# The copy of the attention output moves from ScalarE to VectorE in the twelve middle blocks

### What does this kernel compute?

```python
# x: (32, 56, 56, 64) float32, channels last
x = depthwise_conv3x3(x, kernel with its centre tap set to 0) + x     # 'SAME' padding
xf = x.reshape(B, N, C)                                               # N = 3136, C = 64
f = einsum('bnc,cd->bnd', xf, kernel_f)                               # d = 8
g = einsum('bnc,cd->bnd', xf, kernel_g)
h = einsum('bnc,cd->bnd', xf, kernel_h)
s = einsum('bnd,bmd->bnm', g, f)
beta = softmax(s, axis=-1)
o = einsum('bnm,bmc->bnc', beta, h)
return gamma * o.reshape(B, H, W, C) + x
```

### Which lines change?

ScalarE keeps the copy of block 0 and of the last block. The copies of blocks 1 to 12 go to VectorE, as an instruction in its own order behind the block's last sum. It waits for the same two semaphores, writes the same tile, takes the same row sum along and signals the same semaphore.

```diff
 # ScalarE
                 exponential(u)
-                if a >= 1 and m == 1:
-                    keep_o(a - 1)
+                if a == 1 and m == 1:
+                    keep_o(0)
 # VectorE
+            def keep_o(a):
+                dve.wait_ge(s["pv_done"], (a + 1) * UNITS)
+                after(dve, s["scaled"], a - 1)
+                if first:
+                    dve.tensor_scalar(mem.o[:, a % 2, :], mem.o_of(a)[:, 0:BP], mem.gamma[:, :], None, ALU.mult, ALU.add,
+                                      accum_out=mem.sums[:, ALL + a:ALL + a + 1]).then_inc(s["o_copied"], 1)
+                else:
+                    dve.tensor_scalar(mem.o[:, a % 2, :], mem.o_of(a)[:, 0:BP], mem.gamma[:, :], None, ALU.mult)\
+                        .then_inc(s["o_copied"], 1)
...
             def unit(a, m):
                 add_up(a, m)
+                if m == FULL and 0 < a < LAST:
+                    keep_o(a)
                 B, Q = prepared_in(a), query_in(a)
```

### Where does the old version spend its time?

How to read it: one execution, slowest core, us unless ns; L and a number is a source line. 1 busy time by engine, 2 the same in 40 slices (tenths; PEclk the granted TensorE clock), 3 DMA queues, 4 the chain that set the end, 5 groups by cost and what they waited for, 6 DMA issues and landing times.

```text
span 486.1 us, 7325 instructions; the slowest of 8 cores (481.9 to 486.1 us)
## 1 busy us (share of the span) xinstructions
PE 451.1 (93%) x2414; PEld 151.8 (31%) x2414; DVE 378.1 (78%) x511; ACT 340.6 (70%) x456; POOL 327.2 (67%) x249
## 2 busy tenths in 40 slices
PE   6788787999999999999999999999999999999990
PEld 2444432322333223333233333322322322222330
DVE  6744969999978888798997879776867767776673
ACT  6465655577776777777777777787787777787761
POOL 6834599797995989859798243574666746556751
PEclk9757899799999999999999999999999999999997
DMA  8200000002002020020200201010100101000010
GB/s 225 76 2 1 1 1 0 1 1 49 20 12 58 1 48 20 12 57 3 47 21 10 59 20 32 19 29 20 28 22 10 39 1 30 20 15 34 2 38 26
DMA packets 22976, 13.51 MB, mean 28 GB/s; under 512 B 18170, under 2 KB 22676, under 8 KB 22804
## 3 DMA queue, kind: packets, MB, share of 16 engines
q1 hardware_dynamic: 22932, 12.99, 9.9%
HBM read 6.69 MB, written 3.30 MB: 21 GB/s over the span
## 4 chain that ended last, share of the span: by engine, by line
PE 66%; DVE 17%; issue 7%; ACT 5%; DMA 2%; SPq 1%; POOL 0%; DVEq 0%; ACTq 0%; POOLq 0%
PE turn_ps L586 42%; PE s_ps L559 13%; DVE acc_ps L981 8%; ACT p L716 2%; PE turn_ps L599 2%; PE turn_ps L581 2%; PE acc_ps L489 2%; DVE stack L870 2%; DVE y L857 1%; PE turn_ps L489 1%; DMA x<-in_x 1%; PE turn_ps L526 1%; ACT tap_out L738 1%; PE turn_ps L342 1%; DVE acc_ps L921 1%
## 5 line engine op out<-in xcount | busy, mean ns | idle before, releaser
L716 ACT ACTIVATE p<-s_ps 128x896 f32<-128x896 f32 x336 | 292.7, 918 | 98.0 <-PE s_ps L559 97.2
L586 PE MATMUL turn_ps<-p,h 128*64 128x448 f32 x1344 | 297.5, 560 | 0.0
L981 DVE TENSOR_TENSOR acc_ps<-acc_ps,p 128x896 f32<-128x896 f32 x202 | 221.8, 1098 | 42.3 <-ACT p L716 31.3
L1118 POOL TENSOR_TENSOR acc_pool<-acc_pool,p 128x896 f32<-128x896 f32 x57 | 119.3, 2093 | 49.2 <-ACT p L716 48.3
L586 PEld LDWEIGHTS turn_ps<-p,h 128*64 128x64 f32 x1344 | 80.8, 137 | 130.4 <-issue 128.0
L559 PE MATMUL s_ps<-fg 51*128 51x448 bf16 x672 | 100.7, 361 | 6.4 <-ACT p L716 3.7
L1103 POOL TENSOR_TENSOR y<-y,tap_out 128x448 f32<-128x448 f32 x70 | 89.2, 1274 | 25.9 <-ACT tap_out L738 20.1
L559 PEld LDWEIGHTS s_ps<-fg 51*128 51x128 bf16 x672 | 24.6, 93 | 125.5 <-ACT p L716 81.0
L1118 POOL TENSOR_TENSOR acc_pool<-p 128x896 f32<-128x896 f32 x13 | 29.0, 2230 | 36.6 <-ACT p L716 36.6
L1098 POOL TENSOR_SCALAR tap_out<-x,taps 128x448 f32<-128x448 f32 x56 | 45.6, 814 | 0.0
L1125 POOL TENSOR_TENSOR scaled<-o,rden 128x448 f32<-128x448 f32 x13 | 14.9, 1143 | 26.0 <-DMA rden<-rden_hop 26.0
(11 more groups left out here) (97 smaller groups left out, 247.7 us busy)
## 6 DMA issues: line engine op xcount, KB each, us to landing
rden<-rden_hop SPq DMA_DIRECT2D x26, 112.0 KB, 2.8
out<-out_block SPq DMA_DIRECT2D x13, 224.0 KB, 1.9
x<-in_x SPq DMA_DIRECT2D x1, 1682.0 KB, 10.4
x<-in_x SPq DMA_DIRECT2D x6, 232.0 KB, 5.3
fg<-stack SPq DMA_TRANSPOSE x52, 2.4
den_hop<-den SPq DMA_DIRECT2D x26, 1.8 KB
x<-in_x SPq DMA_DIRECT2D x1, 290.0 KB, 3.3
out<-out_block SPq DMA_DIRECT2D x2, 112.0 KB, 1.7
```

The source lines that it names most:

```text
L586: mm = pe.matmul(mem.o_of(a)[ch, 0:BP], mem.h[:, q, m, ch], mem.p[:, (a * FULL + m) % SLOTS, i, :], start=(m == 0), stop=False)
L716: act.activation(mem.p[:, n % SLOTS, :, :], mem.s_ps[:, u % 2, :, 0:BP], ACT.Exp)\
L981: dve.tensor_tensor(to, before, tile, ALU.add).then_inc(s["dve_sums"], 1)
L1118: pool.tensor_tensor(mem.acc_pool[:, :, :], before, tile, ALU.add).then_inc(s["pool_sums"], 1)
```

### How long did it take before?

| | |
|---|---|
| median of 3 runs | 487.64 us (487.54 to 488.25) |
| the profiled execution's own time | 487.97 us |
| its span on the slowest core (481.9 to 486.1 us over the eight) | 486.1 us |
| TensorE busy | 451.1 us (93%) |
| VectorE busy | 378.1 us (78%) |
| ScalarE busy | 340.6 us (70%) |
| GpSimd busy | 327.2 us (67%) |
| chain that ended last | TensorE 66%, VectorE 17%, issue 7%, ScalarE 5% |

### Faster or slower?

New time over old: 0.9915, so faster.

The changed kernel takes 484.39 us, the median of 6 runs, against 487.99 us for the kernel before; the ratio is 0.9915 with a 95% interval of 0.9894 to 0.9936.

What follows compares the result with a forecast made beforehand. TensorE was taken to set the pace where the change acts. From 487.64 us, less 1.8 us late gain, plus 2.1 us early loss, came about 487.9 us; allowing for partly absorbed delays it said 487.7 us, range 485.6 to 490.0.

Steps and rivals of the forecast that it cites:

- TensorE sets the pace: In the seven middle blocks TensorE is busy 28.3 to 29.0 of every 29 us, so savings count only where it waits.
- ScalarE's copy is what it waits for: Copy between two pairs of exponentials; TensorE pays in the next scores, 3.7 us in ten waits, none over 0.4 us.
- VectorE's price: Copy behind the joined sum: 0.61 us, with the accumulator read an estimated 0.75 us, without a new wait.
- The size of the late gain: Six late block ends: 0.4 us at every second end and 0.2 us at the others, 1.8 us gained.
- The failed step: Early half, blocks 2 to 7: 3 x 0.1 us at projections plus 3 x 0.6 us at denominators, 2.1 us lost.
- Most of VectorE's 0.75 us would pass through to the denominators' product: Early half: denominators wait for the feature split behind VectorE's sums, some 0.6 us lost three times.
- At even ends the projection would wait for the copy: Early half: projections of the next features wait for the copy; no gain, perhaps 0.1 us lost, three times.
- The rival that came true: VectorE absorbs the early copy too, TensorE's exponential waits go at all twelve ends, 484.5 us; chance of faster 0.34.

Runs made afterwards that it cites:

- the first comparison: The changed kernel, with the copies of blocks 1 to 12 on VectorE, timed in six executions against the kernel before: 484.39 against 487.99 us, ratio 0.9915.

### Why the prediction missed

The kernel works through 14 blocks of queries, 0 to 13. TensorE makes scores, ScalarE takes their exponentials, TensorE multiplies these with the values. The late half is blocks 8 to 13; in the early half, blocks 2 to 7, TensorE also projects new features, which VectorE splits before the product for the denominators. The projection waits for the copy of the output.

**The main cause.** ScalarE's copy stood between two exponentials whose scores TensorE had already made, and TensorE could not make the next scores before the second of them. The copy with its wait pushed that exponential from 0.81 to 1.76 us behind the first, over a slack of 0.35 us, and TensorE lost 0.60 us behind every even block's end. Behind an odd end, where the copy falls between two pairs of units, it lost 0.17 us. Taken away at twelve ends this is 4.6 us, of which VectorE, now in charge of the copy, gives back 1.4 us in the early half. In means over the cores, blocks 2 to 13 fell from 351.91 to 348.62 us. With an idle copy of the same length and wait put back on ScalarE, while VectorE kept the real one, they stood at 351.72 us, each late block within 0.02 us of before. That run shows the cause.

**What was right.** That TensorE sets the pace, that a saving counts only where it waits, that ScalarE's copy is what it waits for, and that the late half gains with nothing lost there: with the change at the six late ends alone, blocks 8 to 13 took 167.76 us, as with the whole change. VectorE's price was right as well, estimated at 0.75 us for copy and read; it measured 0.68 + 0.08 us. In the late half nothing waits for the copy: even a second copy on VectorE left blocks 8 to 13 at 167.76 us.

**The size of the late gain was too small.** It was put at 0.4 and 0.2 us in turn, 1.8 us for six ends; it measured 0.60 and 0.17 us, 2.3 us. It was taken from TensorE's waits for exponentials, ten of them, 3.7 us, none over 0.4 us. But only five of these are the copy's, 0.43 us each behind even ends; the other five, 1.5 us, are in the changed kernel too. And the hold-up also stretches the score products themselves, which no wait shows. The distance from one group of weighted products to the next, 1.99 us before and 1.38 us after, has it all.

**The failed step: the early half would lose 2.1 us.** It gained 0.96 us in the mean of the cores (181.82 to 180.86 us), and 0.64 us with the change at the early ends alone. Two terms were wrong, 1.8 us and 0.3 us of loss.

- *Most of VectorE's 0.75 us would pass through to the denominators' product at three ends, 0.6 us each.* TensorE's wait for the split had been seen on one core, 0.48 us in block 2 and 0.15 us in block 6, and was taken for the rule. On all eight cores before, blocks 3 to 7 hold that wait once; in the other 39 cases the split is done in time. It comes only where VectorE is late at the odd end before. In the changed kernel that was so in 10 of 24 places (block 2 on six cores, block 4 on one, block 6 on three), and these blocks took 0.2 to 1.6 us more than the 30.41 or 30.03 us of the other 14, where VectorE had worked off the copy before the split could begin. That is 1.0 us a core, of which 0.3 us was there before: 0.7 us lost, and not 1.8. Against it stands the 0.17 us gained at each of the three odd ends, 0.5 us, which the prediction had counted for the late half alone.
- *At even ends the projection would wait for the copy, so that nothing is gained.* VectorE's join of the sums, which the copy follows, had been read at 213.75 us at the end of block 4, 2.9 us behind the last weighted product. That was not unusual before: 2.3 to 3.2 us on the eight cores. But in the changed kernel it began 2.07 to 2.29 us behind on five of the eight, and on time, 1.7 to 2.1 us behind at an even end, the copy is ready for the projection. Core 6 of the changed kernel, on time at the end of block 4:

```profile
210.64 1.02 PE L581 MATMUL turn_ps<-p_left,h 128*128 128x448 f32 x2
...
212.71 1.09 DVE L955 TENSOR_TENSOR total<-acc_ps,acc_pool 128x896 f32<-128x896 f32 x1
...
213.72 0.68 DVE L991 TENSOR_SCALAR_CACHE_REDUCE o<-turn_ps,gamma 128x448 f32<-128x448 f32 x1
...
214.63 1.22 PE L489 MATMUL turn_ps<-w,y 128*128 128x160 f32 x8
```

and core 1, late at the same place:

```profile
205.49 1.02 PE L581 MATMUL turn_ps<-p_left,h 128*128 128x448 f32 x2
...
208.51 1.09 DVE L955 TENSOR_TENSOR total<-acc_ps,acc_pool 128x896 f32<-128x896 f32 x1
...
209.52 0.68 DVE L991 TENSOR_SCALAR_CACHE_REDUCE o<-turn_ps,gamma 128x448 f32<-128x448 f32 x1
...
210.25 1.22 PE L489 MATMUL turn_ps<-w,y 128*128 128x160 f32 x8 [0.70 <-DVE o L991]
```

The join comes 2.07 us behind the product in the one and 3.02 us in the other. On time the whole 0.60 us is gained; late, the wait is paid for it, 0.70 us here and at most 1.00 us. In the profiled execution of the changed kernel 9 of 24 such ends waited, 5.3 us over the eight cores, 0.7 us a core. So the term exists, but in a third of the cases, and the three even ends gained 1.9 us a core less this 0.7 us, in place of losing 0.3.

**The rival that came true** was the forecast's own: VectorE absorbs the copy in the early half too, with 484.5 us as its time. The number fits better than its reason does, since VectorE does not absorb all of it (1.4 us comes back) and the savings at the ends are larger than they were put.

**What stays open.** The blocks account for 3.3 us of the 3.6 us between the medians, and the interval allows 3.1 to 5.2 us. The spans of the cores agree with the blocks: in the mean of all executions they fell from 482.1 to 479.1 us, and the slowest core's from 484.9 to 482.2 us. What is left has two possible places, and no run tells them apart. The opening, up to the end of block 1, scatters in all kernels between 116.1 and 118.7 us (means of the cores, one profiled execution each) and not with what was changed. And the time outside the slowest core's span was 3.4 us in the 25 executions of the kernel before beside the runs, against 1.9 us in the changed kernel and its variants; in the profiled execution of the kernel before it was 1.9 us too (487.97 less 486.1), and for the others of the first comparison the spans are not on record. This part explains why the kernel with the idle copy on ScalarE was timed 1.2 us faster than before with blocks and slowest span as before. What makes it longer no run shows.

### What carries over to other kernels?

Price an instruction that stands in front of a bottleneck's feeder by the distance between the feeder's instructions less the slack of the place, since work and wait in the same place add before the slack is taken off: here 0.27 us and 0.08 us alone, and 0.60 us together. Measure the loss from one fixed instruction of the busy engine to the next in a disturbed and an undisturbed place, and not by the idle time in a wait's row. Before taking a wait on one core as typical, read the same place on the other cores and blocks; a share of the cases, and not one of them, belongs in the sum. And compare the spans of the cores beside the times: some 1.5 us of time lay outside them here and would have passed for an effect.

### What did the runs show of the hardware?

Why VectorE is late at some ends and on time at others was not expected. In the changed kernel it comes down to one instruction of 8 columns, the shift behind the row maxima. On core 1, in block 4:

```profile
194.99 1.13 POOL L1117 TENSOR_TENSOR y<-y,tap_out 128x448 f32<-128x448 f32 x1
195.04 1.13 DVE L907 TENSOR_SCALAR stack<-smax 128x8 bf16<-128x8 f32 x1
196.07 3.50 DVE L981 TENSOR_TENSOR acc_ps<-acc_ps,p 128x896 f32<-128x896 f32 x3
```

and on core 0, in the same block:

```profile
199.63 1.18 POOL L1117 TENSOR_TENSOR y<-y,tap_out 128x448 f32<-128x448 f32 x1
199.63 0.19 DVE L907 TENSOR_SCALAR stack<-smax 128x8 bf16<-128x8 f32 x1
199.71 3.51 DVE L981 TENSOR_TENSOR acc_ps<-acc_ps,p 128x896 f32<-128x896 f32 x3
```

The same instruction takes 0.19 us when it starts with GpSimd's addition and 1.13 us when it starts 0.05 us behind it; it then ends with that addition. Behind GpSimd's longer additions of 2.1 us it takes up to 2.14 us. VectorE does not catch up between here and the block's end, so the join comes later by as much: 3.02 us behind the product in place of 2.07 us. Block 2's losses go back to the same place: on six cores the shift in block 1 took 2.07 to 2.13 us, and block 2 31.0 to 32.0 us; on two it took 0.19 us, and block 2 30.4 us. That the delay starts here is read from the traces (on all eight cores the joins follow this duration), and was not tried by a run. Nor is it shown why the two engines meet differently from core to core.

The Trainium skill, page "SBUF — State Buffer", section "Who interferes with whom", says that VectorE and GpSimd share one pair of ports as an exclusive lock, which a tensor_scalar in a 2-port mode takes part in and its form with an accumulator output does not. The trace agrees with both: the shift without an accumulator takes up to 2.14 us, and the copy with one took 0.674 to 0.678 us in all twelve places on the slowest core, in five of them beside a GpSimd instruction that had begun before it. The copy also reads PSUM and not SBUF, and no run here shows which of the two keeps it free.
